# A decoder layer in one kernel: a written order per engine for the last five attention steps

## The diff under test

Steps 32 to 36 (`d0` to `d4`) no longer call `step`. Each engine has a written list for them. The work is the same, entry for entry; what differs is the order within an engine's list, and two rules. First, `exp_scores` and `exps` of pairs 5 to 7 of batch 30 use `n_pair` for the odd pairs, as all of batch 31 did before. Second, the sync queue calls the feed-forward head (11 loads) in step 33 in place of step 35, and `store_q` stands ahead of `stack_k`.

```diff
+TURNS_FROM = 5
             def in_turn(st, j, off):
-                return st.i is None and st.t - off == B - 1
+                return st.i is None and (st.t - off == B - 1 or st.t - off == B - 2 and j >= TURNS_FROM)
 # sync
-                if st.i is None and st.t == B + 3:
-                    tiles_free(sp)
-                    ffn.sync(sp, head=True)
...
+            store_x1(d0, 2)
+            store_k(d0, 1)
+            store_o(d0, 5)
+            store_m(d0, 3)
+            stack_m(d0, 3)
+            store_q(d0, 1)
+            stack_k(d0, 1)
+            stack_q(d0, 1)
+            store_x1(d1, 2)
+            tiles_free(sp)
+            ffn.sync(sp, head=True)
+            store_o(d1, 5)
+            store_m(d1, 3)
+            stack_m(d1, 3)
...
 # tensor: exp_scores
-                if j > 0 and in_turn(st, j, off):
-                    pe.wait_ge(max_done[-1], B)
-                    if j > 1:
-                        pe.wait_ge(exp_done[j - 2], B)
+                if in_turn(st, j, off):
+                    if j % 2:
+                        pe.wait_ge(max_done[-1], B)
+                    if j > 1 or st.t - off == B - 1:
+                        pe.wait_ge(exp_done[j - 2], st.after(off, int(j < 2)))
                 elif j > 0 or st.past(off):
                     pe.wait_ge(exp_done[j - 1], st.after(off, int(j == 0)))
...
+            exp_scores(d0, 7, 5)
+            attend(d0, 1, 5)
+            max_scores(d0, 3, 3)
+            exp_scores(d0, 0, 4)
+            piece(d0, "turn_g")
+            piece(d0, "proj_v")
+            max_scores(d0, 4, 3)
+            exp_scores(d0, 1, 4)
+            piece(d0, "inverse")
...
+            exp_scores(d1, 7, 5)
+            max_scores(d1, 3, 3)
+            attend(d1, 1, 5)
+            max_scores(d1, 4, 3)
+            exp_scores(d1, 0, 4)
...
+            exp_scores(d2, 7, 5)
+            max_scores(d2, 3, 3)
+            attend(d2, 1, 5)
+            exp_scores(d2, 0, 4)
+            max_scores(d2, 4, 3)
+            piece(d2, "turn_o1")
...
+            max_scores(d2, 7, 3)
+            attend(d2, 0, 4)
+            exp_scores(d2, 4, 4)
+            piece(d2, "turn_m")
+            piece(d2, "turn_o0")
+            exp_scores(d2, 5, 4)
+            exp_scores(d2, 6, 4)
+            exp_scores(d3, 7, 5)
+            attend(d3, 1, 5)
+            exp_scores(d3, 0, 4)
...
 # scalar
+            exps(d0, 7, 5)
+            values_out(d0, 1, 5)
+            exps(d0, 0, 4)
+            turned_hi(d0, 1, "turn_g", gT, "inverse", gT_hi)
...
+            exps(d0, 5, 4)
+            q_rows_out(d0, 2)
+            q_full(d0, 1)
+            m_rows_out(d0, 3)
+            q_high(d0, 1)
+            exps(d0, 6, 4)
...
```

More of the change, by code:

```diff
@@ L54 @@
 LOOP_STEPS = 21
-END_STEP = B + LAST_OFF
 class Shared:
@@ L520, in _ @@
                     sp.dma_start(w.picks[:], picks).then_inc(raw_in, 16)
-            run_steps(sp, step, 0, LOOP_FIRST, LOOP_STEPS, END_STEP)
+            run_steps(sp, step, 0, LOOP_FIRST, LOOP_STEPS, B)
+            d0, d1, d2, d3, d4 = (Step(B + d) for d in range(LAST_OFF))
+            store_x1(d0, 2)
[12 more added lines that the diff above has]
+            stack_m(d1, 3)
+            store_o(d2, 5)
+            store_m(d2, 3)
+            stack_m(d2, 3)
+            store_o(d3, 5)
+            store_o(d4, 5)
             for r in range(R):
@@ L717, in attend @@
                     last.then_inc(pv_done[g], 1)
-                if half == 1 and st.i is None and st.t - off == B - 1:
-                    ffn.tensor(pe, head=True)
             def step(st):
                 exp_scores(st, 7, 5)
[L723 to L727, removed]
                 max_scores(st, 3, 3)
@@ L778, in _ @@
             pe.wait_ge(w_in, 16)
-            run_steps(pe, step, FIRST_STEP, LOOP_FIRST, LOOP_STEPS, END_STEP)
+            run_steps(pe, step, FIRST_STEP, LOOP_FIRST, LOOP_STEPS, B)
+            d0, d1, d2, d3, d4 = (Step(B + d) for d in range(LAST_OFF))
+            exp_scores(d0, 7, 5)
[6 more added lines that the diff above has]
+            exp_scores(d0, 1, 4)
@@ new lines, in _ @@
+            piece(d0, "inverse")
+            max_scores(d0, 5, 3)
+            exp_scores(d0, 2, 4)
+            piece(d0, "turn_o1")
+            piece(d0, "proj_k")
+            exp_scores(d0, 3, 4)
+            max_scores(d0, 6, 3)
+            attend(d0, 0, 4)
+            exp_scores(d0, 4, 4)
+            max_scores(d0, 7, 3)
+            piece(d0, "turn_h2")
+            piece(d0, "turn_o0")
+            exp_scores(d0, 5, 4)
+            max_scores(d0, 0, 2)
+            piece(d0, "turn_q")
@@ new lines, in _ @@
+            piece(d0, "proj_q")
+            max_scores(d0, 1, 2)
+            piece(d0, "turn_m")
+            exp_scores(d0, 6, 4)
+            max_scores(d0, 2, 2)
+            piece(d1, "proj_v")
+            exp_scores(d1, 7, 5)
[3 more added lines that the diff above has]
+            exp_scores(d1, 0, 4)
+            piece(d1, "turn_o1")
+            exp_scores(d1, 1, 4)
+            max_scores(d1, 5, 3)
+            piece(d1, "turn_q")
@@ new lines, in _ @@
+            exp_scores(d1, 2, 4)
+            max_scores(d1, 6, 3)
+            exp_scores(d1, 3, 4)
+            max_scores(d1, 7, 3)
+            attend(d1, 0, 4)
+            exp_scores(d1, 4, 4)
+            max_scores(d1, 0, 2)
+            piece(d1, "turn_m")
+            exp_scores(d1, 5, 4)
+            max_scores(d1, 1, 2)
+            piece(d1, "turn_o0")
+            exp_scores(d1, 6, 4)
+            max_scores(d1, 2, 2)
+            exp_scores(d2, 7, 5)
+            max_scores(d2, 3, 3)
@@ new lines, in _ @@
+            attend(d2, 1, 5)
+            exp_scores(d2, 0, 4)
+            max_scores(d2, 4, 3)
+            piece(d2, "turn_o1")
+            exp_scores(d2, 1, 4)
+            max_scores(d2, 5, 3)
+            exp_scores(d2, 2, 4)
+            max_scores(d2, 6, 3)
+            exp_scores(d2, 3, 4)
+            max_scores(d2, 7, 3)
[4 more added lines that the diff above has]
+            exp_scores(d2, 5, 4)
@@ new lines, in _ @@
+            exp_scores(d2, 6, 4)
+            exp_scores(d3, 7, 5)
+            attend(d3, 1, 5)
+            exp_scores(d3, 0, 4)
+            exp_scores(d3, 1, 4)
+            piece(d3, "turn_o1")
+            exp_scores(d3, 2, 4)
+            exp_scores(d3, 3, 4)
+            exp_scores(d3, 4, 4)
+            attend(d3, 0, 4)
+            exp_scores(d3, 5, 4)
+            exp_scores(d3, 6, 4)
+            piece(d3, "turn_o0")
+            exp_scores(d4, 7, 5)
+            pe.wait_ge(o_set, B)
@@ L780, in _ @@
+            pe.wait_ge(v_done, B)
+            pe.wait_ge(mT_done, B)
+            ffn.sums(pe)
+            attend(d4, 1, 5)
+            ffn.tensor(pe, head=True)
+            piece(d4, "turn_o1")
             pe.wait_ge(heads_done[0], B)
@@ L794, in exps @@
                                ACT.Exp, scale=SOFTMAX_SCALE).then_inc(exp_done[j], 1)
-                if j == PAIRS - 1 and st.i is None and st.t - off == B - 1:
-                    tiles_free(act)
-                    ffn.scalar(act, head=True)
             def with_bias(to, bank, bias, done):
@@ L1010, in _ @@
                 act.activation(to[:, HI], raw, ACT.Copy).then_inc(setup_a, 1)
-            run_steps(act, step, FIRST_STEP, LOOP_FIRST, LOOP_STEPS, END_STEP)
+            run_steps(act, step, FIRST_STEP, LOOP_FIRST, LOOP_STEPS, B)
+            d0, d1, d2, d3, d4 = (Step(B + d) for d in range(LAST_OFF))
+            exps(d0, 7, 5)
+            values_out(d0, 1, 5)
+            exps(d0, 0, 4)
+            turned_hi(d0, 1, "turn_g", gT, "inverse", gT_hi)
+            v_out(d0, 2)
+            exps(d0, 1, 4)
+            exps(d0, 2, 4)
+            k_high(d0, 1)
+            exps(d0, 3, 4)
+            values_out(d0, 0, 4)
+            exps(d0, 4, 4)
+            turned_hi(d0, 1, "turn_h2", h2T, "proj_q", h2T_hi)
+            exps(d0, 5, 4)
[4 more added lines that the diff above has]
+            exps(d0, 6, 4)
+            exps(d1, 7, 5)
+            values_out(d1, 1, 5)
+            exps(d1, 0, 4)
+            v_out(d1, 2)
+            exps(d1, 1, 4)
+            q_rows_out(d1, 2)
+            exps(d1, 2, 4)
+            exps(d1, 3, 4)
+            values_out(d1, 0, 4)
+            exps(d1, 4, 4)
+            m_rows_out(d1, 3)
+            exps(d1, 5, 4)
+            exps(d1, 6, 4)
+            exps(d2, 7, 5)
+            values_out(d2, 1, 5)
+            exps(d2, 0, 4)
+            exps(d2, 1, 4)
+            exps(d2, 2, 4)
+            exps(d2, 3, 4)
+            values_out(d2, 0, 4)
+            exps(d2, 4, 4)
+            m_rows_out(d2, 3)
+            exps(d2, 5, 4)
+            exps(d2, 6, 4)
+            exps(d3, 7, 5)
+            values_out(d3, 1, 5)
+            exps(d3, 0, 4)
+            exps(d3, 1, 4)
+            exps(d3, 2, 4)
+            exps(d3, 3, 4)
+            exps(d3, 4, 4)
+            values_out(d3, 0, 4)
+            exps(d3, 5, 4)
+            exps(d3, 6, 4)
```

(79 more changed lines are left out.)

## The program it belongs to

```python
x = x + attn(layernorm(x))        # FFT-unit projections, bind, cumsum, unbind
x = x + xattn(layernorm(x), ctx)  # 16 heads of width 16
x = x + ffn(layernorm(x))         # token shift, squared relu, sigmoid gate

# the middle one, where the change acts
Qp = Q @ Wq + bq;  Kp = K @ Wk + bk;  Vp = Kp @ Wv + bv
scores = einsum('bhqd,bhkd->bhqk', Qh, Kh) / sqrt(dh)
Oh = Qh + einsum('bhqk,bhkd->bhqd', softmax(scores), Vh)
```

## Where the time went without the edit

| | |
|---|---|
| time, median of 3 (lowest to highest) | 1177.33 us (1174.13 to 1178.63) |
| profiled execution: own time, span | 1177.89 us, 1176.0 us |
| PE, DVE, ACT, POOL busy, share of the span | 94%, 86%, 79%, 48% |
| PE busy in each 25 us from 800 to 925 us | 21.53, 17.81, 18.72, 20.27, 20.41 |
| granted PE clock there (1.00 is full) | 0.93, 0.93, 0.57, 0.75, 0.93 |
| PE busy in 775 to 800 us, and in 925 to 950 us | 24.74, 25.00 |
| median time to land: `q_scratch` store; `k_stack` and `q_stack` loads (two kinds of each) | 3.5 us; 4.7, 3.6 and 4.2, 4.9 us |
| one exponential of a pair (ACT L793) | 1.030 us |

### Its profile

The page is one execution under the profiler, slowest core; times in us unless marked ns, Lnnn a source line. Parts: engine busy times, 40 slices in busy tenths (PEclk is TensorE's granted clock), DMA queues, the critical chain, the costliest instruction groups (busy, mean ns, idle before and its releaser), DMA issues.

```text
span 1176.0 us, 28023 instructions
## 1 busy us (share of the span) xinstructions
PE 1107.0 (94%) x8888; PEld 881.4 (75%) x8888; DVE 1014.0 (86%) x2341; ACT 931.7 (79%) x1515; POOL 569.4 (48%) x972
## 2 busy tenths in 40 slices
PE   7587999999999999999999999999777999999997
PEld 6466777777777778777777777776444888888886
DVE  5679899999999999999999999997525899999995
ACT  6556889888888888898888988886536777777774
POOL 1443455544555454555545554544113666656562
PEclk8788999999999999999999999999858999999999
DMA  4155476556665565665666655656413232323321
GB/s 129 46 141 132 131 164 166 134 144 158 157 176 133 133 159 152 161 162 132 145 156 158 178 130 136 162 133 167 107 44 119 64 107 81 106 92 95 104 75 46
DMA packets 135739, 150.44 MB, mean 128 GB/s; under 512 B 10112, under 2 KB 115072, under 8 KB 135680
## 3 DMA queue, kind: packets, MB, share of 16 engines
q1 hardware_dynamic: 135680, 149.70, 48.9%
HBM read 89.37 MB, written 60.29 MB: 127 GB/s over the span
## 4 chain that ended last, share of the span: by engine, by line
PE 81%; ACT 2%; DMA 2%; DVE 2%; issue 1%; POOL 1%; SPq 1%; POOLq 0%; ACTq 0%; DVEq 0%
PE bank L562 11%; PE bank L714 10%; PE bank L1509 9%; PE bank L604 8%; PE t_pair L696 8%; PE n_pair L674 7%; PE bank L572 7%; PE bank L1546 5%; PE n_pair L1509 4%; PE bank L547 4%; PE bank L627 2%; PE bank L1502 1%; PE n_pair L1502 1%; PE t_pair L1531 1%; PE bank L653 1%
## 5 line engine op out<-in xcount | busy, mean ns | idle before, releaser
L1097 DVE TENSOR_REDUCE neg_max<-n_pair 128x4 f32<-128x1024 f32 x256 | 311.2, 1216 | 46.4 <-PE n_pair L674 46.3
L793 ACT ACTIVATE probs<-t_pair 128x1024 f32<-128x1024 f32 x252 | 259.5, 1030 | 39.7 <-PE bank L714 20.1
L1373 POOL TENSOR_TENSOR o_sb<-q_rows,heads 128x256 f32<-128x256 f32 x64 | 46.7, 730 | 194.8 <-DVE heads L1112 194.8
L696 PE MATMUL t_pair<-q_stack,k_stack 51*128 51x256 f32 x1008 | 126.4, 330 | 12.7 <-ACT probs L793 7.3
L674 PE MATMUL n_pair<-k_stack,q_stack 48*128 48x256 f32 x1024 | 122.5, 317 | 12.1 <-DVE neg_max L1097 10.3
L714 PE MATMUL bank<-probs,v_sb 128*32 128x256 f32 x2048 | 131.9, 400 | 0.2 <-ACT probs L793 0.2
L604 PE MATMUL bank<-wf,hT 128*128 128x512 f32 x384 | 111.0, 428 | 8.7 <-DVE wf L1232 6.1
L696 PEld LDWEIGHTS t_pair<-q_stack,k_stack 51*128 51x128 f32 x1008 | 78.3, 191 | 53.9 <-issue 29.0
L674 PEld LDWEIGHTS n_pair<-k_stack,q_stack 48*128 48x128 f32 x1024 | 80.0, 190 | 46.5 <-issue 20.4
L1281 POOL TENSOR_TENSOR var_eps<-moments,eps_sb 128x2 f32<-128x2 f32 x64 | 17.7, 277 | 187.6 <-DVE moments L1030 187.6
L714 PEld LDWEIGHTS bank<-probs,v_sb 128*32 128x32 f32 x2048 | 59.6, 113 | 49.2 <-ACT probs L793 8.0
(11 more groups left out here) (181 smaller groups left out, 2932.2 us busy)
## 6 DMA issues: line engine op xcount, KB each, us to landing
k_scratch<-k_parts SPq DMA_DIRECT2D x32, 512.0 KB, 4.4
k_stack<-k_scratch SPq DMA_DIRECT2D x64, 256.0 KB, 4.7
q_scratch<-q_parts SPq DMA_DIRECT2D x32, 512.0 KB, 3.5
q_stack<-q_scratch SPq DMA_DIRECT2D x64, 256.0 KB, 4.2
x_sb<-in_x SPq DMA_DIRECT2D x32, 256.0 KB, 4.7
cT<-in_ctx SPq DMA_DIRECT2D x32, 256.0 KB, 4.8
k_stack<-k_scratch SPq DMA_DIRECT2D x64, 128.0 KB, 3.6
q_stack<-q_scratch SPq DMA_DIRECT2D x64, 128.0 KB, 4.9
```

The costliest lines, as they stand in the source:

```text
L696: last = pe.matmul(pair[:, 512 * c + s * S:512 * c + (s + 1) * S], k_stack[rows, r, j, s * P:(s + 1) * P], q_stack[rows, r, j], start=True ...
L793: act.activation(probs[:, 2 * (j % 4):2 * (j % 4) + 2].rearrange("p h s n -> p (h s n)"), pair[:], ACT.Exp, scale=SOFTMAX_SCALE).then_inc( ...
L1097: v.tensor_reduce(neg_max[:, st.slot(off), :, 2 * j:2 * j + 2].rearrange("p s c -> p c s"), n_pair[:].rearrange("p (c s n) -> p c s n", c= ...
```

## A guess before measuring

No engine is full; one batch's chain through all engines and entries behind needless waits set the time. Gains of 1.5 + 2 + 1.8 + 2.7 = 8 us plus 1 us of clock: 1177.3 - 9 = 1168 us, 8 in 10 between 1161 and 1175.

## On the chip

About level: a run takes 0.26% less time than it did.

The changed kernel took 1173.66 us (median of 20 runs, 1169.78 to 1178.88) against 1176.67 us of the kernel before (20 runs, 1174.13 to 1179.99): ratio 0.9974, 95% interval 0.9962 to 0.9986. It is 3 us faster, where 9 were forecast.

A forecast was written before the change was run, and what follows sets the result against it.

The forecast's parts named there:

- the sum of the forecast's gains: Steps 32 to 35: 1.5 + 2 + 1.8 + 2.7 = 8 us, and 1 us from TensorE's clock; 9 us in all.
- the strongest way to the other side: Step 33: eleven head loads ahead of batch 30's maxima store hold it up by 10 us; time then about 1180 us.
- a slower kernel: Whole kernel: slower by over 0.5%, chance 0.07.
- Attend within the wait of steps 32 and 33: Attend's second half, 3.15 us, runs while the maxima return from DRAM; about half credited, 1.5 us.
- that of step 35: Step 35: attend, 3.57 us, fills the maxima's wait; batch 31's first exponentials start 2.7 us earlier beyond the turn's 1.8.
- The query store ahead of the key loads: Query store ahead of four key loads takes 3.1 us less than 6.60; perhaps 2 us reach the chain.
- The turn of the maxima ahead of pair 5: Step 34: the turn of the last maxima no longer stands behind pair 5, which waits for pair 4's exponential; 1.8 us earlier.
- The two bank pairs for pairs 5 to 7: Step 35: with both bank pairs in use attend's exponentials are there in time; counted within the 2.7 us.
- The clock: TensorE idles less and may be granted more clock: 1 us.

## Review

### Why the forecast was right in direction and three times too large

Step lengths below are from one store of a batch's row maxima to the next, each read from one trace; where two traces run the same code their steps still differ by up to 1.9 us.

**The main cause: the early head loads took most of the gain back.** The sync queue issues the eleven loads of the feed-forward head (2.7 MB) in step 33 in place of step 35. With these loads put back where they stood and all else changed, the kernel took 1165.72 us, ratio 0.9894; with them early, 1173.66 us, ratio 0.9974. The reorder as such gained 1.1%, some 12 us, and the early loads cost 9.4 of them. The same loads moved alone, in the kernel before, made it slower by 0.65% (0.43 to 0.87%), at 1186.85 us against 1177.95. Two things add up. The store of batch 30's maxima stood behind eleven loads in a queue that issues in order: it was issued 6.92 us after its data was ready. Then its 48 KB, behind 2.7 MB of loads and a 256 KB store, took 5.8 us in place of 1.6. TensorE, which needs these maxima for the next scores, idled 7.77 us; with the loads put back it had no wait there. No run separates the late issue from the slow landing.

The Trainium skill, page "DMA: Bandwidth & Descriptors", section "Queues, rings and completion order", says that each DMA engine takes the descriptors of one queue in ring order. The traces agree: in the changed kernel the last of the eleven loads had landed by about 851.8 us (845.83 + 6.0), the 256 KB store behind it by 852.5 and the maxima's store behind both by 852.7. The maxima's store took 5.8 us from issue, and 6.9 where the loads alone were moved, against 1.6 without them.

**The step that failed** is the sum of the forecast's gains, 9 us: it set the delay by the head loads at nothing. The forecast named them only as the strongest way to the other side (held up by 10 us, the gains eaten, about 1180 us) and gave a slower kernel a chance of 0.07. They cost 9.4 us. The trace of before had the numbers for an estimate: the eleven issues take 6.7 us there (876.38 to 883.05), and the store of x1 rows that they wait for goes out at 842.19. With the 4.3 us from that store to the loads that the kernel with the loads alone moved shows (841.70 to 846.02), they would fill the queue from 846.5 to 853.2, with the maxima ready at 849. The course described for that case came about: the maxima were held up by 11.1 us (6.92 + 4.2), and TensorE waited for them. What kept the kernel from being slower was that the gains were larger than forecast, some 12 us in place of 9.

**The gains, term by term.** Attend within the wait of steps 32 and 33, forecast 1.5 us, and within that of step 35, forecast 2.7 us: together 4.2. With the head loads put back, and attend behind pair 0 again in all four steps, the kernel lost 4.8 us, 1170.52 against 1165.72. The mechanism and the sum were right. The split is less sure: the traces put 3.4 us into step 32 and 3.7 into steps 35 and 36, more in all than the times show.

The query store ahead of the key loads, forecast 2 us: alone, in the kernel before, it moved step 33 by 0.16 us and the time by a ratio of 0.9982 (0.9963 to 1.0001); in the reordered kernel with the head loads put back its undoing made step 33 longer by 3.0 us. Its worth depends on who else is late. Before, the scores waited for the queries only 1.27 us, as TensorE itself came late. Whether the run's time follows by 3 us stays open: the ratios were 0.9920 (0.9893 to 0.9947) and 0.9894 (0.9874 to 0.9914). The forecast counted only the faster landing, 3.1 us. The store also left 2.6 us earlier, 3.6 us after the maxima's store in place of 6.2, as it no longer stood behind the issue of the key loads.

The turn of the maxima ahead of pair 5, forecast 1.8 us: step 34 fell from 24.06 to 21.33 us with the head loads put back, 2.7 us. No run isolates the turn from the rest of that step, and the difference is hardly above the scatter of single steps.

The two bank pairs for pairs 5 to 7 were counted within the 2.7 us of step 35, as what makes attend's exponentials ready in time. In the times they were worth nothing: without them, the head loads put back in both kernels, the ratio was 0.9884 (0.9862 to 0.9906) against 0.9894 (0.9874 to 0.9914). In the traces they do what the forecast says: without them attend ended 3.6 us later, counted from the maxima's store, pair 0 of batch 31 started 2.2 us later, and steps 35 and 36 were 2.3 us longer. Why the times don't follow stays open.

The largest miss among the gains is step 33: from 22.95 us to 17.43 with the head loads put back, 5.5 us, where about 2 were forecast. The rows divide it in two. The scores of batch 31's pair 0, which need the queries, started 19.8 us after the maxima's store before and 16.2 us after it with the head loads put back, 3.6 us less. The other 1.9 us are a turn of the maxima that the forecast saw in step 34 and missed in step 33. The old order had it behind the scores of batch 31's pair 1, which wait for VectorE; the new list has it ahead of them:

```python
            max_scores(d1, 0, 2)
            piece(d1, "turn_m")
            exp_scores(d1, 5, 4)
            max_scores(d1, 1, 2)
```

In the trace of before (L674 the scores of pairs 0 and 1, L617 the turn):

```profile
845.95 0.50 PE L674 MATMUL n_pair<-k_stack,q_stack 48*128 48x256 f32 x4 [1.27 <-DMA q_stack<-q_scratch]
...
847.85 0.50 PE L674 MATMUL n_pair<-k_stack,q_stack 48*128 48x256 f32 x4 [1.16 <-DVE neg_max L1097]
848.28 0.29 PE L617 MATMUL bank<-idb_sb,max_parts 128*128 128x128 bf16 x2
```

and with the head loads put back (L692 the scores of pair 0, L635 the turn):

```profile
841.52 0.50 PE L692 MATMUL n_pair<-k_stack,q_stack 48*128 48x256 f32 x4 [0.93 <-DMA q_stack<-q_scratch]
...
841.95 0.29 PE L635 MATMUL bank<-idb_sb,max_parts 128*128 128x128 bf16 x2
```

From the scores of pair 0 to the turn it is 2.33 us before and 0.43 us after. No run undoes this order alone.

**The clock.** The forecast gave 1 us for a TensorE that may be granted more clock. In the changed kernel the granted clock in 850 to 875 us was 0.58, as before (0.57); with the head loads put back it was 0.77. The scores of pairs 1 and 2, next after the wait, took 0.79 and 0.80 us in the changed kernel, at the lower level of 1.2 GHz, and 0.50 each with the head loads put back. The early loads aren't the whole reason for a low clock, though. In the changed kernel it stood at 0.50 already in 845 to 850 us, most of which lies ahead of the idle 7.77 us, and the half of attend ahead of that wait took 3.64 us both there and with the head loads put back, against 1.93 at the full clock. What part of the 9.4 us is clock and what part is the wait itself, no run separates.

### What to carry to other kernels

Before loads are moved to an earlier place in an in-order queue, look at the next small transfer behind them that an engine waits for, and count both parts of its delay: the issue time of all that stands ahead, and its bytes. Loads for the next stage belong behind the last round trip that is on the path, not at the first moment when their tiles are free. Work moved into a wait gains what it measures only as long as that wait stands, and a second remedy for the same wait has to be timed by itself: here the second bank pair shortened the traced step by 2.3 us and the run by nothing that can be seen.

### What the runs showed that I had not expected

A single pair of traces overstated the change: spans 8.1 us apart, medians 3.0. The changed kernel's trace was its fastest run, and 3.1 us of the 8.1 lay ahead of the first changed instruction. A mark ahead of the changed stretch, and lengths counted from it, are the safer reading; yet even these differ from the medians (with attend put back, the marked stretch is 8.4 us longer, the run 4.8).

A 48 KB store behind 2.7 MB of loads took 5.8 us from issue to the next entry, and 6.9 us in the other kernel, against 1.6 us alone.
